# Ranking keys on and above the diagonal, and low key halves masked on VectorE

## The chip, the cores and the metric

One core of a Trainium2 chip runs the whole kernel. The metric is the device time of one execution in microseconds (us). The kernel before takes 602.8 us, the median of 3 runs (602.31 to 603.59).

## The reference

The input x (8 batches of 32 rows by 512 points) is layer-normalised into features. Two graph layers follow, which use four orders of the 512 points of each batch: the points are quantized to ten bits per coordinate, and sorted by a Morton key, by the same key with two coordinates exchanged, and by two Hilbert keys.

```
keys = [_morton_key(q), _morton_key(qt), _hilbert_key(q), _hilbert_key(qt)]
return [jnp.argsort(kk, axis=1) for kk in keys]
...
neigh = gather(feats, inds)             # K = 10 neighbours in each order
scores = einsum('bihd,bjhd->bhij', qh, qh) / sqrt(32); attn = softmax(scores)
fused = einsum('bhij,bjhd->bihd', attn, qh) @ W_lin.T + b_lin
```

After each layer come an instance norm, a leaky relu and a maximum over the neighbours. The result is added to x, and a sigmoid attention and a gated feed-forward network end the kernel. Everything up to the four orders is the prologue in what follows.

## The kernel before, in words

The prologue makes 32 rows of keys (4 orders by 8 batches), each of 512 keys. A point's rank in its row is the number of smaller keys. Keys are numbered so: rows 0 to 7 and 8 to 15 are the two Morton orders, 16 to 31 the two Hilbert orders. 24 of the rows (CMP, line 27) are ranked by TensorE and ScalarE, the last 8 by GpSimd and VectorE.

For a TensorE row, two accumulated matmuls of small contraction form all differences of 128 keys (a tile) with the 512 keys of the row, four tiles to a row (compare, line 1122, into banks 0 to 3 and 4 to 7 in turn). ScalarE applies Sign in place and sums each line into counts (count, line 876). A rank is (511 - sum) / 2 (line 1434). The operands of these matmuls, RA, RB, LA and LB (line 185), are zeroed first (lines 620 and 751); six transfers then write constant rows into them (line 458, semaphore key_rows_in), and the bytes of the keys, cut by VectorE into chunks, go to DRAM and come back as rows (lines 470 and 465, semaphores chunk_out and chunk_in).

For a VectorE row, a row of 512 keys is sent to all partitions (key_rows_of, line 482, 512 KB each, four slots); GpSimd makes the lower differences (line 657) and VectorE compares and sums (line 1427). Its own keys per partition come through split_scratch and two transposes on TensorE (line 1149) into own (line 1417).

The curve's keys are made on VectorE by a loop over nine bits (line 1376). Between them it finishes small parts of the weight folding and, at one bit, the low half of the transposed features (fT_low, line 1367), which TensorE and ScalarE prepare ahead of the comparisons (prepare(0, 0) to prepare(0, 3): transposes, a cast pair, and the z matmuls of centre, line 966). TensorE starts comparing when chunk_in, key_rows_in, z_ready and fT_lo have come (lines 1138 to 1141).

When the ranks are there, VectorE makes one-hot matrices from them (line 1448), TensorE multiplies the features by these (the sort, line 948), and ScalarE and VectorE write the sorted features as a high and a low fp16 half (s_hl). The scores of pass 0 want these halves spread over four heads, each head in its own partitions and zero elsewhere (keys). The high halves of the first pass are masked by ScalarE (masked_high), the low halves of batches 2 and 3 by VectorE (line 1468), and the low halves of batches 0 and 1 go by 16 transfers on SP's queue (heads_in, line 528) into a part of keys that ScalarE has cleared (line 895).

Four passes follow, each of 43 steps in a software pipeline over all engines: scores, maximum, exponential, sums, products. Their spare work (the next pass's sort, its transfers) is put at fixed steps. Each engine's program is written out by hand, runs in order, and waits on semaphores.

Of the kernel before, what the change touches and what calls it, by code (L numbers as in the profile page):

```python
# [20 lines left out]
BH = 4  # L21
# [3 lines left out]
HEADS = 4  # L25
BITS = 10
NT = N // 128
CMP = 3 * B
# [76 lines left out]
def build(nc, d):  # L105
    ctx = ExitStack()
    with ctx:
# [58 lines left out]
        neg_ident = sb("neg_ident", [128, 128], BF16)  # L166
        mx = sb("mx", [128, 2, BH * HEADS], BF16)
# [9 lines left out]
        chunk_words = sb("chunk_words", [128, 192], F32)  # L177
# [34 lines left out]
        key_rows = take(4 * 2 * N).rearrange("p (s a n) -> p s a n", s=4, a=2)  # L212
        low_dif = take(8 * N).rearrange("p (s n) -> p s n", s=8)
        XK, T1, T2, XH = (take(3 * 64).bitcast(I32).rearrange("p (w a j) -> p w a j", w=3, a=2) for _ in range(4))
        T3 = take(4 * 64).bitcast(I32).rearrange("p (c j) -> p c j", c=4)
        split = take(2 * 64).rearrange("p (c j) -> p c j", c=2)
        xyz, xyz_r, xyz_up = (take(3 * 32).rearrange("p (c j) -> p c j", c=3) for _ in range(3))
        xyz_q = take(3 * 32).bitcast(I32).rearrange("p (c j) -> p c j", c=3)
# [8 lines left out]
        chunks_h = chunk_words[:, 128:192].bitcast(BF16).rearrange("p (c j) -> p c j", c=4)  # L227
# [26 lines left out]
        def spread(v, n):  # L254
# [5 lines left out]
            "coords x_in consts masks fold_in operands_zeroed key_rows_in weights first_consts points_in chunk_out chunk_in split_out split_in rows_in0 rows_in1 rows_in2 rows_in3 "  # L260
            "bind_in ffn_w alpha_ready signed hardened bound frep0 frep1 stored "

            "scales_ready scales_psum chunks_done chunks_h_done chunk_h_in split_done own_psum own_ready cmp_ready act_counted low_ready dve_counted ranked "
# [140 lines left out]
        def heads_ready(eng, q):  # L404

            n = BH * q + (BH if q else 2)
            eng.wait_ge(S["sorted_low"], n)
            eng.wait_ge(S["sorted_sb"], 3 * n)
            eng.wait_ge(S["keys_zeroed"], 1 + 8 * (q % 2))
            past(eng, q, "sc_ready")  # L410

        def head_in(eng, q, i):

            m, h = i % M, i // M
            r = slice(C * m + 8 * h, C * m + 8 * h + 8)
            bs, parts = (slice(0, BH), slice(0, 2)) if q else (slice(0, 2), slice(1, 2))
            eng.dma_start(keys[q % 2][r, bs, parts, h, :], s_hl[r, bs, parts, :]).then_inc(S["heads_in"], 16)  # L417
# [11 lines left out]
        Y_BANK = (4, 5)  # L429


        @block.sync
        def _(sp):
# [38 lines left out]
            sp.wait_ge(S["chunk_out"], 16 * 2)  # L472
            operands_in(0, 2 * B, "chunk_in")
# [8 lines left out]
            def key_rows_of(j):  # L482
                i = j - H0
                row = flat[:, N * j:N * j + N]
                sp.dma_start(key_rows[:, i % 4, :, :],
                             bass.AP(row.tensor, row.offset, [[0, 128], [2 * B * N, 2], [1, N]]))\
                    .then_inc(S[f"rows_in{i % 4}"], 16)
# [4 lines left out]
            sp.dma_start(chunk_dram[:, 2 * B * N:].rearrange("c (p j) -> p c j", j=32), chunks_h[:, :, :])\  # L492
                .then_inc(S["chunk_out"], 16)
            sp.wait_ge(S["chunk_out"], 16 * 3)
            operands_in(2 * B, CMP, "chunk_h_in")
            for j in range(H0 + 1, H0 + 4):
                key_rows_of(j)
            for j in range(H0 + 4, 2 * B):
                sp.wait_ge(S["dve_counted"], j - H0 - 3)
# [81 lines left out]
            for i in range(HEAD_DMAS):  # L581
                heads_in(0, i)
# [33 lines left out]
        def _(pool):  # L616
# [6 lines left out]
            link(g.memset(w3bd[:, :, :], 0.0))  # L623
# [7 lines left out]
            g.memset(xq[:, :, BH * ROWS:], 0.0)  # L631
            for k in range(2):
                pool.dma_start(atT[COLS:CONTRACT, k, :], d["c_points"]).then_inc(S["masks"], 16)
            for q in range(len(PASSES)):
                w = BH * OUTS[PASSES[q][1]]
                pool.dma_start(value_dram[q][HEADS, N:N + 16, :], d["c_zero"][:, 0:w]).then_inc(S["z_pad"], 16)


# [10 lines left out]

            pool.wait_ge(S["own_ready"], 1)  # L650

            def lower_differences(j):
                i, slot, half = j - H0, j % 4, j % 2
                pool.wait_ge(S[f"rows_in{slot}"], 16 * (i // 4) + 16)
# [83 lines left out]
        def _(act):  # L738
# [15 lines left out]
            def prepare(q, j):  # L754
# [3 lines left out]
                def sorted_out(b):  # L758
# [11 lines left out]
                    if q and b == 0:  # L770
                        act.wait_ge(S["heads_in"], 16 * HEAD_DMAS * q)
# [44 lines left out]
                elif j == 1:  # L816
# [4 lines left out]
                    nc.scalar.copy(fT[:, 0, :], bank[6][:, :]).then_inc(S["fT_hi"], 1)  # L821
# [36 lines left out]
            for l in range(2):  # L858
                O = OUTS[l]
                act.wait_ge(S["folded"], 2 * l + 1)  # L860
                link(nc.scalar.activation(wfull[l], bank[0][:, 0:O], ACT.Copy, scale=W_SCALE))
# [3 lines left out]
                for b in range(BH):  # L865
                    r = slice(C * b, C * b + C)
                    nc.scalar.copy(wcen[l][r, O * b:O * b + O], bank[1][r, 0:O])
                    nc.scalar.mul(wdif[l][r, O * b:O * b + O], bank[1][r, 64:64 + O], -1.0)
# [796 lines left out]
```

## Time and profile before

| what | value |
|---|---|
| median of the runs | 602.8 us (602.31 to 603.59) |
| the profiled execution | 601.97 us, its span 600.2 us |
| mean granted TensorE clock | 0.935 |
| busy share: TensorE, VectorE, ScalarE, GpSimd | 81%, 79%, 58%, 64% |
| first comparison on TensorE | 36.64 us |
| ranks written | 104.70 us |
| first scores of pass 0 | 134.02 us |

The profile is one execution; times count from the start of its span. The page gives the busy time of each engine, the chain of work that ended last, and groups of instructions by line. PE is TensorE, PEld its weight loads, DVE VectorE, ACT ScalarE, POOL GpSimd, SPq the transfers that SP issues. A granted clock of 1.00 is 2.4 GHz and of 0.5 is 1.2 GHz.

### The profile page before, as it was taken

To read this page: it belongs to the slowest core of one execution; us is meant where nothing else is said; L and a number is where in the kernel's file an instruction comes from. 1 tells how busy PE (TensorE), PEld (TensorE's weight loads), DVE (VectorE), ACT (ScalarE), POOL (GpSimd) and SP (SyncE) were. 2 spreads that over 40 slices of the span, in tenths; PEclk is the share of its full clock that TensorE was granted. 3 is DMA by queue.
4 is the path that set the end of the run, shared out by engine and by line. 5 is a ranking of instruction groups with operands and counts; after the bars stand their busy time and mean duration, and the time that the engine had idled before them with its cause. 6 is when DMAs were issued, how large, how long until landed. Compare 5 with 4: busy or idle time off the path is not lost.

```text
span 600.2 us, 15653 instructions
## 1 busy us (share of the span) xinstructions
PE 488.0 (81%) x5295; PEld 315.2 (53%) x5300; DVE 476.0 (79%) x1533; ACT 346.8 (58%) x741; POOL 381.1 (64%) x460
## 2 busy tenths in 40 slices
PE   1767773658877998799999889999988888888967
PEld 1733331135534665455577566668755455666746
DVE  6888399966999776998877687887899589779751
ACT  7439996663575664646566465556554653654151
POOL 9640398026555888667888866777877978776000
PEclk9979998876999998999999899999995979998988
DMA  3200541237665253138245677726574111110000
GB/s 81 41 19 5 132 140 20 72 91 304 236 222 195 100 121 71 32 114 253 87 105 139 180 232 226 232 64 158 124 224 157 54 35 38 51 44 17 1 0 36
DMA packets 54062, 66.82 MB, mean 111 GB/s; under 512 B 8934, under 2 KB 41626, under 8 KB 53960
## 3 DMA queue, kind: packets, MB, share of 16 engines
q1 hardware_dynamic: 42484, 57.86, 33.1%
q10 hardware_dynamic: 10464, 7.77, 4.1%
q8 instruction: 42, 0.69, 0.5%
q0 software_dynamic: 1040, 0.25, 0.3%
q14 instruction: 32, 0.26, 0.1%
HBM read 36.84 MB, written 21.38 MB: 97 GB/s over the span
## 4 chain that ended last, share of the span: by engine, by line
POOL 50%; issue 20%; DVE 16%; PE 6%; SPq 4%; DMA 2%; ACT 1%; POOLq 1%; DVEq 0%
POOL xq L685 26%; POOL at L703 21%; DVE arena L1427 5%; DVE arena L1448 2%; SPq L417 2%; PE bank L1030 2%; PE bank L1037 1%; POOL arena L720 1%; DMA arena<-split_scratch 1%; POOL arena L657 1%; DVE arena L1388 1%; DVE arena L1385 1%; DVE arena L1386 1%; DVE arena L1383 1%; POOL arena L723 1%
## 5 line engine op out<-in xcount | busy, mean ns | idle before, releaser
L703 POOL TENSOR_TENSOR at<-ex,rs 120x336 f32<-120x336 f32 x172 | 130.5, 759 | 106.7 <-DVE rs L1570 106.4
L685 POOL TENSOR_TENSOR xq<-arena 128x480 f16<-128x480 f32 x172 | 178.0, 1035 | 26.3 <-ACT arena L773 21.1
L902 ACT ACTIVATE ex<-bank 120x336 f32<-120x336 f32 x172 | 77.4, 450 | 162.7 <-PE bank L1183 106.4
L1559 DVE TENSOR_REDUCE mx<-bank 120x16 bf16<-120x336 f32 x172 | 85.4, 497 | 73.0 <-PE bank L1175 71.5
L1195 PE MATMUL bank<-ident,at 120*84 120x120 f32 x688 | 108.5, 283 | 24.4 <-POOL at L703 23.7
L910 ACT COPY atT<-bank 84x480 f32<-84x480 f32 x172 | 95.2, 554 | 21.4 <-PE bank L1195 20.4
L1175 PE MATMUL bank<-arena,xq 128*128 128x84 f16 x1376 | 89.8, 212 | 14.3 <-DMA arena<-arena 8.6
L1195 PEld LDWEIGHTS bank<-ident,at 120*84 120x84 f32 x688 | 71.6, 126 | 55.9 <-POOL at L703 49.5
L1209 PE MATMUL bank<-atT,val 106*32 106x120 f32 (+1 forms) x1376 | 94.3, 288 | 0.9 <-DVE ymax L1584 0.8
L1175 PEld LDWEIGHTS bank<-arena,xq 128*128 128x128 f16 x1376 | 77.0, 103 | 29.4 <-POOL xq L685 10.9
L1563 DVE TENSOR_REDUCE sm<-ex 120x16 f32<-120x336 f32 x172 | 84.6, 492 | 0.0
L1209 PEld LDWEIGHTS bank<-atT,val 106*32 106x32 f32 (+1 forms) x1376 | 50.9, 127 | 33.6 <-issue 32.2
L1167 PE MATMUL bank<-inner_mask,rows_ind 128*128 128x336 bf16 x168 | 56.2, 334 | 11.7 <-ACT ex L902 11.7
L1126 PE MATMUL bank<-arena 128*128 (+1 forms) x187 | 46.9, 397 | 17.0 <-ACT bank L879 11.9
L879 ACT ACTIVATE bank<-bank 128x512 f32<-128x512 f32 x96 | 55.6, 579 | 8.7 <-PE bank L1126 8.7
L1183 PE MATMUL bank<-mx,neg_ident 120*128 120x336 bf16 x172 | 57.1, 332 | 1.1 <-DVE mx L1559 1.1
L1579 DVE BATCH_NORM_STATS2 bst<-bank 128x6 f32<-128x120 f32 (+1 forms) x258 | 55.8, 244 | 0.7 <-PE bank L1209 0.5
L1584 DVE TENSOR_REDUCE ymax<-bank 128x12 f32<-128x120 f32 (+1 forms) x172 | 55.9, 325 | 0.0
L1448 DVE TENSOR_SCALAR arena<-iota,ranks 128x512 f16<-128x512 f16 x160 | 54.2, 406 | 0.2 <-DVE ranks L1434 0.2
L960 PE MATMUL bank<-arena,fT 128*32 128x512 f16 x512 | 41.6, 405 | 13.8 <-DVE arena L1448 11.2
L657 POOL TENSOR_SCALAR arena<-arena,own 128x512 f32<-128x512 f32 x32 | 33.4, 1060 | 28.1 <-DMA arena<-split_scratch 28.1
L1570 DVE RECIPROCAL rs<-sm 120x16 f32<-120x16 f32 x172 | 43.2, 251 | 5.0
(204 smaller groups left out, 630.6 us busy)
## 6 DMA issues: line engine op xcount, KB each, us to landing
perm_scratch<-arena SPq DMA_DIRECT2D x24, 512.0 KB, 3.6
arena<-perm_scratch SPq DMA_DIRECT2D x24, 512.0 KB, 5.4
val<-value_scratch SPq DMA_DIRECT2D x86, 105.0 KB
val<-value_scratch SPq DMA_DIRECT2D x86, 52.5 KB
arena<-split_scratch SPq DMA_DIRECT2D x8, 512.0 KB, 5.3
arena<-arena SPq DMA_DIRECT2D x48, 66.0 KB
value_scratch<-stage ACTq DMA_DIRECT2D x10, 256.0 KB, 5.0
arena<-FX SPq DMA_DIRECT2D x32, 64.0 KB, 2.2
```

Of the source, the lines that this page charges most:

```text
L685: ins = g.tensor_tensor(out, src, cen, ALU.subtract)
L703: g.tensor_tensor(by_head(at[0:ROWS, k, :]), by_head(ex[0:ROWS, k, :]), spread(heads(rs[0:ROWS, k, :]), SPAN), ALU.mult).then_inc(S["a_rea ...
L902: nc.scalar.activation(ex[0:ROWS, k, :], bank[k][0:ROWS, 0:BH * COLS], ACT.Exp, scale=HEAD_SCALE)\
L910: nc.scalar.copy(atT[0:COLS, k, :], bank[2 + k][0:COLS, 0:BH * ROWS]).then_inc(S["aT_sb"], 1)
L1167: nc.tensor.matmul(sc, rows_ind[:, :], msk, start=True, stop=False, skip_group_check=True)
L1175: ins = nc.tensor.matmul(sc[:, COLS * b:COLS * b + COLS], xq[:, k, ROWS * b:ROWS * b + 128], keys[par][:, b, a, :, G * t:G * t + SPAN], st ...
L1183: nc.tensor.matmul(bank[k][:, 0:BH * COLS], neg_ident[0:ROWS, :], spread(mx[0:ROWS, k, :], SPAN), start=False, stop=True, skip_group_check ...
L1195: ins = nc.tensor.transpose(bank[2 + k][0:COLS, ROWS * b:ROWS * b + ROWS], at[0:ROWS, k, COLS * b:COLS * b + COLS], ident[0:ROWS, 0:ROWS])
L1209: ins = nc.tensor.matmul(bank[Y_BANK[k]][r:r + O, c:c + ROWS], val[:, s % SLOTS, O * b:O * b + O], atT[:, k, ROWS * b:ROWS * b + ROWS], st ...
L1448: ins = v.tensor_scalar(perm[:, n % 8, m, :], iota[:, :], ranks[:, r:r + 1], None, ALU.is_equal)
L1559: v.tensor_reduce(heads(mx[0:ROWS, k, :]), score_columns(k), AX.X, ALU.max).then_inc(S["mx_done"], 1)
L1563: v.tensor_reduce(heads(sm[0:ROWS, k, :]), by_head(ex[0:ROWS, k, :]), AX.X, ALU.add).then_inc(S["sum_done"], 1)
```

## The change

TensorE ranks 28 rows instead of 24 (CMP), GpSimd and VectorE the last 4. Of each of these rows only the blocks on and above the diagonal are compared, 512, 384, 256 and 128 columns; ScalarE writes the signs to SBUF, and TensorE sums columns of the off-diagonal blocks against a column of ones for the missing lower blocks (sum_columns); VectorE subtracts these sums before the ranks. The loops of compare and count are written out. The preparation of the features moves from ahead of the comparisons to between rows 16 and 23. The Morton bytes go through DRAM in two halves, each with its own wait. The weight folding takes separate banks for its two layers. The curve's operations are reordered and wait for named operations. The loop over bits starts directly after the statistics of x, and the normalised features FX are made behind the cut of the curve's keys; fT_low comes after the first of VectorE's four rows. GpSimd's transfers of w3bd, b12, c_points and c_zero move behind its masked weights. The transposes of the own keys go to bank 7, at row 16. All low halves of pass 0 are masked by VectorE; the 16 head transfers and the clearing are left out. The diff, cut to its core:

```diff
-CMP = 3 * B
+CMP = 3 * B + 4
...
-        key_rows = take(4 * 2 * N).rearrange("p (s a n) -> p s a n", s=4, a=2)
+        key_rows = take(2 * 2 * N).rearrange("p (s a n) -> p s a n", s=2, a=2)
...
+        FOLD_BANK = (0, 4)
+        FT_BANK = (7, 6, 6, 6)
+        CMP_TILES = ((0,), (1, 3), (2,))
+        FT_AT, Z_AT = 2 * B + 1, 2 * B + 5
...
-            sp.wait_ge(S["chunk_out"], 16 * 2)
-            operands_in(0, 2 * B, "chunk_in")
+                sp.wait_ge(S["chunk_out"], 16 * (m + 1))
+                operands_in(B * m, B * (m + 1), f"chunk_in{m}")
...
-            for i in range(HEAD_DMAS):
-                heads_in(0, i)
...
+            def count(j):
+                if j >= 2:
+                    act.wait_ge(S["col_done"], j - 1)
+                for part, tiles in enumerate(CMP_TILES):
+                    act.wait_ge(S["cmp_ready"], 3 * j + part + 1)
+                    for nt in tiles:
+                        ins = nc.scalar.activation(sign_tile(j, nt), compared(j, nt), ACT.Sign,
+                                                   accum_out=counts[:, NT * j + nt:NT * j + nt + 1])
+                    ins.then_inc(S["act_counted"], 1)
+            for j in range(CMP):
+                count(j)
+                if j == FT_AT - 1:
+                    prepare(0, 0)
+                if j == FT_AT + 1:
+                    prepare(0, 1)
+                if j == Z_AT + 1:
+                    prepare(0, 3)
...
-            v = keys[0][:, 0:2, 1, :, :].rearrange("p b h s -> p b (h s)").bitcast(F32)
-            nc.scalar.copy(v, window(zero_col[:, :], 0, [[0, 2], [0, v.shape[2]]])).then_inc(S["keys_zeroed"], 1)
...
+            def compare(j):
+                for part, tiles in enumerate(CMP_TILES):
+                    if j >= 2:
+                        pe.wait_ge(S["act_counted"], 3 * (j - 2) + part + 1)
+                    for nt in tiles:
+                        for L, R in ((LA, RA), (LB, RB)):
+                            ins = nc.tensor.matmul(compared(j, nt), cols(L, N * j + 128 * nt, 128),
+                                                   cols(R, N * j + 128 * nt, N - 128 * nt), start=(L is LA), stop=(L is LB))
+                    ins.then_inc(S["cmp_ready"], 1)
+            def sum_columns(j):
+                pe.wait_ge(S["act_counted"], 3 * j + 3)
+                for tile in range(1, NT):
+                    for nt in range(tile):
+                        ins = nc.tensor.matmul(column_sums(j, tile), cols(sign_tile(j, nt), 128 * (tile - nt), 128), ones16[:, 0:1],
+                                               start=(nt == 0), stop=(nt == tile - 1))
+                ins.then_inc(S["col_done"], 1)
+            pe.wait_ge(S["chunk_in0"], 16 * 4)
+            pe.wait_ge(S["key_rows_in"], 16 * 6)
+            pe.wait_ge(S["fold_taken"], 4)
+            for j in range(CMP):
+                if j == B:
+                    pe.wait_ge(S["chunk_in1"], 16 * 4)
+                if j == 2 * B:
+                    pe.wait_ge(S["split_in"], 16)
+...
+                    pe.wait_ge(S["chunk_h_in"], 16 * 4)
+                compare(j)
+                if j >= 2:
+                    sum_columns(j - 2)
+                if j == FT_AT:
+                    pe.wait_ge(S["own_ready"], 1)
+                    prepare(0, 0)
+                if j == Z_AT:
+                    pe.wait_ge(S["fT_lo"], 1)
+                    prepare(0, 1)
+                    prepare(0, 2)
+            sum_columns(CMP - 2)
+            sum_columns(CMP - 1)
...
+                if i == 0:
+                    dve.wait_ge(S["fT_hi"], 1)
+                    fT_low(0)
+            dve.wait_ge(S["act_counted"], 3 * CMP)
+            dve.wait_ge(S["col_done"], CMP)
...
+            link(v.tensor_tensor(counted[:, :, 1:NT], counted[:, :, 1:NT],
+                                 column_sums(0, 1, 3 * CMP).rearrange("p (j n) -> p j n", n=NT - 1), ALU.subtract))
...
-                        if q == 0 and b >= 2:
+                        if q == 0:
```

## Rows read from the trace of the kernel before

**Rows 1.** The page's chain that ended last, by engine.
```profile
POOL 50%; issue 20%; DVE 16%; PE 6%; SPq 4%; DMA 2%; ACT 1%; POOLq 1%; DVEq 0%
```

**Rows 2.** ScalarE's timeline: start us, length us, operation, what ended its idle time.
```profile
39.96 0.58 ACT L879 ACTIVATE bank<-bank 128x512 f32<-128x512 f32 x1 [7.13 <-PE bank L1126]
40.55 0.59 ACT L879 ACTIVATE bank<-bank 128x512 f32<-128x512 f32 x1
...
98.96 0.57 ACT L879 ACTIVATE bank<-bank 128x512 f32<-128x512 f32 x1
```

**Rows 3.** Groups by line, 0 to 140 us: count, busy us, mean ns.
```profile
L1126 PEld LDWEIGHTS bank<-arena 128*128 (+1 forms) x192 | 19.2, 101 | 44.0 <-issue 29.8
L765 ACT COPY arena<-bank 128x512 f32<-128x512 f32 x4 | 2.3, 581 | 6.1 <-PE bank L960 6.1
L902 ACT ACTIVATE ex<-bank 120x336 f32<-120x336 f32 x3 | 1.4, 450 | 6.2 <-PE bank L1183 6.2
```

**Rows 4.** Stretches: busy us per engine, then granted clock, DMA share, GB/s.
```profile
36.20:42.60 6.40, 5.96 (x15) 2.18 (x16) 5.75 (x28) 2.49 (x8) 5.64 (x15) 0.53 0.00 0
42.60:63.60 21.00, 15.49 (x67) 6.41 (x66) 15.60 (x79) 20.66 (x69) 0.00 (x0) 1.00 0.08 18
```

**Rows 5.** TensorE's timeline of the comparisons.
```profile
36.64 7.90 PE L1126 MATMUL bank<-arena 128*128 128x512 bf16 x23 [4.43 <-DVE fT L1368]
...
60.17 1.89 PE L1126 MATMUL bank<-arena 128*128 x8 [0.61 <-ACT bank L879]
```

**Rows 6.** Timeline of the first preparation, ScalarE and TensorE.
```profile
27.19 0.61 ACT L813 CAST cen<-FX 128x512 f16<-128x512 f32 x1
...
28.50 0.79 PE L971 MATMUL bank<-wcen,cen 128*128 128x128 f32 x2
...
31.65 0.56 PE L972 MATMUL bank<-wdif,FX 128*128 128x128 f32 x2
```

**Rows 7.** Timeline: zeroing on ScalarE, transfers issued on SP's queue.
```profile
2.04 10.52 ACT L751 COPY arena<-zero_col 128x6144 f32<-128x6144 f32 x2
...
12.75 2.03 SPq L458 DMA_DIRECT2D arena<-in_c_key_rows  x6
18.50 0.96 SPq L470 DMA_DIRECT2D chunk_scratch<-chunk_words  x2
26.39 1.14 SPq L465 DMA_DIRECT2D arena<-chunk_scratch  x4
58.47 0.38 SPq L476 DMA_DIRECT2D split_scratch<-arena  x1
```

**Rows 8.** Line 470 (the key bytes written to DRAM): issue to landing.
```profile
DMA to landing us min/median/max: 2.4/4.9/7.4
```

**Rows 9.** VectorE's timeline: one bit of the curve, first and next start.
```profile
42.74 0.19 DVE L1379 TENSOR_SCALAR arena<-arena 128x64 int32<-128x64 int32 x1
...
45.77 0.20 DVE L1379 TENSOR_SCALAR arena<-arena 128x64 int32<-128x64 int32 x1
```

**Rows 10.** Timeline: first lower differences on GpSimd, ranks made on VectorE.
```profile
66.21 3.57 POOL L657 TENSOR_SCALAR arena<-arena,own 128x512 f32<-128x512 f32 x4 [24.37 <-DMA arena<-split_scratch]
...
104.70 0.21 DVE L1434 TENSOR_SCALAR ranks<-counts 128x96 f32<-128x96 f32 x1
```

**Rows 11.** Line 485 (the rows of 512 KB): issue to landing.
```profile
DMA to landing us min/median/max: 4.5/5.3/9.7
```

**Rows 12.** Timeline of the sort's end and the first scores.
```profile
120.35 11.77 SPq L417 DMA_DIRECT2D arena<-arena  x16
...
124.17 1.16 DVE L1468 TENSOR_SCALAR arena<-arena,headmask 128x528 f16<-128x528 f16 x4
124.89 0.59 ACT L765 COPY arena<-bank 128x512 f32<-128x512 f32 x1 [1.58 <-PE bank L960]
134.02 0.74 PE L1175 MATMUL bank<-arena,xq 128*128 128x84 f16 x8 [4.90 <-DMA arena<-arena]
135.91 0.45 ACT L902 ACTIVATE ex<-bank 120x336 f32<-120x336 f32 x1 [3.38 <-PE bank L1183]
```

More of the change, by code:

```diff
@@ L866, in _ @@
                     r = slice(C * b, C * b + C)
[L867 to L885 removed]
+                    nc.scalar.copy(wcen[l][r, O * b:O * b + O], parts[r, 0:O])
+                    nc.scalar.mul(wdif[l][r, O * b:O * b + O], parts[r, 64:64 + O], -1.0)
+                nc.scalar.copy(bias[l][:, :], parts[0:1, 128:256]).then_inc(S["fold_taken"], 1)
+            root(2)
+            def count(j):
[15 more added lines that the diff above has]
+                    prepare(0, 3)
             def clear_keys(par, part):
@@ L1114, in _ @@
                     .then_inc(S["folded"], 1)
-            pe.wait_ge(S["fold_taken"], 4)
-            pe.wait_ge(S["consts"], 16 * 3)
-            for j in range(3):
-                prepare(0, j)
-            def compare(j, i4):
-                freed(pe, j, "act_counted")
-                for nt in range(NT):
-                    for L, R in ((LA, RA), (LB, RB)):
-                        ins = nc.tensor.matmul(bank[i4 + nt][:, :], cols(L, N * j + 128 * nt, 128), cols(R, N * j, N),
-                                               start=(L is LA), stop=(L is LB))
-                ins.then_inc(S["cmp_ready"], 1)
@@ L1392, in _ @@
                     v.tensor_tensor(wv_lo[l][:, :], wfull[l], wback[l], ALU.subtract).then_inc(S["folded_low"], 1)
-                if bit == 6:
-                    dve.wait_ge(S["fT_hi"], 1)
-                    fT_low(0)
+            last = 0
+            for bit in range(BITS - 1, 0, -1):
+                low = (1 << bit) - 1
+                m0 = high_bit(0, bit)
+                if last:
+                    marked(last)
+                m1 = high_bit(1, bit)
+                if bit < BITS - 1:
+                    y2 = mark(v.tensor_tensor(swap, either, mask[2], XOR))
+                marked(m0)
+                h0 = mark(v.scalar_tensor_tensor(H[0], mask[0], low, H[0], AND, XOR))
+                if bit < BITS - 1:
+                    marked(y2)
+                    last = mark(v.scalar_tensor_tensor(H[2], swap, 2 * low + 1, H[2], AND, XOR))
+                    marked(last)
+                m2 = high_bit(2, bit)
+                marked(h0)
+                x = mark(v.tensor_tensor(mix, H[0], H[1], XOR))
+                marked(x)
+                o = mark(v.tensor_tensor(either, mix, mask[1], OR))
+                marked(o)
+                h0 = mark(v.scalar_tensor_tensor(H[0], either, low, H[0], AND, XOR))
+                y1 = mark(v.tensor_tensor(swap, either, mask[1], XOR))
+                marked(m2)
+                marked(h0)
+                x = mark(v.tensor_tensor(mix, H[0], H[2], XOR))
+                marked(y1)
+                last = mark(v.scalar_tensor_tensor(H[1], swap, low, H[1], AND, XOR))
+                marked(x)
+                o = mark(v.tensor_tensor(either, mix, mask[2], OR))
+                between(bit)
+                marked(o)
+                h0 = mark(v.scalar_tensor_tensor(H[0], either, low, H[0], AND, XOR))
+                marked(h0)
+            marked(last)
+            link(v.tensor_tensor(swap, either, mask[2], XOR))
+            link(v.scalar_tensor_tensor(H[2], swap, low, H[2], AND, XOR))
             link(v.tensor_tensor(H[1], H[1], H[0], XOR))
```

211 lines of the change are left out of this document (101 added, 110 removed).

## The prediction

> **What bounds the kernel now.** I read the page's chain first: GpSimd holds half of the span [rows 1], all of it in the four passes behind 134 us, which the change leaves alone. The prologue ahead of them is one line of work, and a microsecond saved there is taken off the end, since the passes wait for nothing outside. So I read the timelines of the prologue for what ends last at each join. Four joins matter. The comparisons start at 36.64 us, when VectorE's fT_low lets TensorE go [rows 5]. ScalarE then counts 24 rows of four tiles without a real break, from 39.96 to 99.5 us, one tile every 0.59 to 0.60 us [rows 2]. VectorE's own eight rows end still later, and the ranks are written at 104.70 us [rows 10]. After the sort, the first scores stand 4.90 us waiting for head transfers that SP issued from 120.35 to 132.12 us, and start at 134.02 [rows 12].
>
> **The change, part by part.** All times below are in the profiled execution (601.97 us, span 600.2); the median of the runs is 0.83 us above it, and the forecast is given on that median.
>
> *Start of the comparisons.* fT_low no longer stands ahead of them; the first half of the key bytes does. SP issued the write of these bytes at 18.50 us and could go on only at 26.39 [rows 7], though a landing of line 470 takes 2.4 at best and 7.4 at worst [rows 8]. Ahead in SP's queue are six transfers of long constant rows (issued from 12.75), one partition a row. They now wait for zeroing that is a sixth longer (10.52 us on ScalarE, so 1.75 us more), and are themselves a sixth longer: with some 10 us between their issue and 26.39, about 1.6 us more. I take 26.4 + 1.75 + 1.6 - 0.4 for half the bytes = 29.4 for SP's next issue. The issue of four transfers is 1.14 us, and a landing at least 2.2 (the 2.4 of rows 8 is nearest): the first comparison at T = 32.7. Bounds: if the rows go faster because GpSimd's small transfers no longer run beside them, 26.4 and T = 29.8; if the landing is like the median 4.9 of rows 8, T = 35.4. The weight folding, in two sets of banks now, is done earlier than this and hidden.
>
> Here a rule of the Trainium skill speaks against the halves ("DMA: Bandwidth & Descriptors", section "Queues, rings and completion order"): an engine's count on a semaphore lands only after all earlier writes of that engine. By it the first half can't be ready before the constant rows beside it, as in my sum; without it the 2.4 us would stand, and rival 1 would be the sum.
>
> *First two rows.* TensorE starts at 1.2 GHz: its granted clock was 0.53 over the first 6.4 us of comparisons and 1.00 after that [rows 4]. A matmul of 512 columns took 7.90 / 23 = 0.34 us over this mix and 1.89 / 8 = 0.236 at full clock [rows 5]; at half clock that is 0.43. A row is now 2 x (512 + 384 + 256 + 128) = 2560 columns, five of the old eight matmuls: 2.1 us slow, 1.2 fast. Three rows are compared in the slow 6.4 us, and row 2 can't be counted before sum_columns(0), which stands behind compare(2). So ScalarE starts row 2 at T + 7.0 = 39.7.
>
> *Counting.* A tile of 512 takes 0.60 us from start to start. The exponential over 336 columns takes 0.450 us and a copy of 512 takes 0.581 [rows 3], 0.74 ns a column. Tiles of 512, 384, 256 and 128 then take 0.60 + 0.51 + 0.42 + 0.32 = 1.86 us a row, against 2.41. The 26 rows left are 48.4 us: 88.1. The sums per row on TensorE are six weight loads with a matmul of one column, which the trace doesn't show; a load is 0.10 us [rows 3], so 0.6 at most, nothing at least where loads hide under other matmuls. I take 0.4. TensorE then has 1.2 + 0.4 and hand-offs, 1.7 to 1.85 us a row beside ScalarE's 1.86: just hidden. If a sum cost its full load plus a hand-off each, see rival 2.
>
> *Moved preparation.* On ScalarE the cast pair, the cast of fT and the copy of z with its issue now stand between counts: 0.61 each for four of them [rows 6], and about 0.4 for the issue: 2.9 us, 91.0. On TensorE the z matmuls took from 28.50 to 32.21, 3.7 us [rows 6]; behind compare(21) they hold up sum_columns(20), for which ScalarE waits. With a lead of 3.7 us in counted rows and 3.7 + 1.2 + 0.4 + 0.9 us to that sum, ScalarE stands 2.6 us: 93.6. Bounds 0 (the lead is larger than worked out) and 3.7.
>
> *Tail.* The last sums 0.6, a subtraction 0.2 and the ranks 0.21 [rows 10]: the ranks are written by 94.6 against 104.9, a gain of 10.3 us.
>
> *What must not be late.* The curve: a bit takes 3.03 us from 42.74 to 45.77 [rows 9], 14 operations of which ten wait for the one before; at 0.255 with a wait and 0.125 without, that adds up. The new order has as many operations, but I count five full waits and nine short steps, 2.4 us. With 5.5 us less over nine bits, 2.2 from the start moved up, and fT_low gone, split's write at 58.47 [rows 7] comes at some 49.5. The curve's bytes then land at about 63, when TensorE comes to row 16 (T + 30); 2 us later still costs ScalarE under 1. VectorE's four rows: own keys at 63.5, the first row by 68.5, a stand for fT_low until ScalarE has passed row 18 (73), then three rows of about 4.4 with GpSimd ahead at 3.57 a row [rows 10]. Only two slots are left, so the last row of keys is issued when the second is counted and lands 5.3 us later [rows 11]: all done at 88, 5 us before ScalarE. The worst landing, 9.7, on two rows would put it at 97, 3 us late. GpSimd's moved transfers fall into its 24.37 us of idle time [rows 10]; the ones now behind the fold are wanted only after the comparisons.
>
> *Masks.* Four more masks each for batches 0 and 1 take 1.16 us a batch on VectorE [rows 12], 2.4 us with their waits, between one-hots that the sort needs. The head transfers and the clearing go (the clearing was off the path). Scores could then start at about 130.8, 3.2 us earlier in the old times. But ScalarE is next: its last batch's copy, at 124.89, waits for TensorE's sort [rows 12], which I put 1.7 us later (an estimate: 2.4 less about 0.7, as TensorE had sorts queued behind those one-hots). ScalarE was idle 3.38 us ahead of the first exponential at 135.91 [rows 12], thus ready at 132.53; it is now ready at 134.2, and the exponential gains 1.7. Bounds: 3.2 if nothing of the delay reaches ScalarE, 1.0 (3.38 - 2.4) if all of it does. SP's queue is freed of 11.77 us, so value loads come no later.
>
> **Sum.** 10.3 + 1.7 = 12.0 us. Span 588.2, profiled 590.0, median 590.8.
>
> **The rivals.**
>
> 1. *The first half lands in 2.4 us.* For it: rows 8 have that landing. Against it: two transfers share that semaphore, and SP stood until 26.39 all the same. SP goes on at 21, the constant rows become the limit, T = 28 and the gain 4.7 more, cut to about 3 since row 16 then waits for the curve: 588.
>
> 2. *TensorE becomes the bound at full clock.* For it: my 1.85 is almost 1.86, three waits a row break its stream, and one-column matmuls behind a full load are in no row. With 0.1 us more for each of the six, a row takes 2.3 us: 26 x 0.44 = 11.4 more, less 2.6 that the z stall then repeats: 599.6. Against it: loads ran beside matmuls before, 19.2 us within the matmuls' time [rows 3].
>
> 3. *VectorE's rows end last*, through two late landings as above: 594.
>
> 4. *The clock falls back (slower).* The place is the compare loop. If TensorE's breaks between three small groups a row keep it at 1.2 GHz, a row costs 2.1 + 0.8 = 2.9 to 3.0 us on TensorE, and 26 rows take 28 us more: 619. It decides from about 2.3 us a row on. For it: the 0.53 that it starts with [rows 4]. Against it: with the old loop it was busy 1.89 of 2.41 us and had 1.00 [rows 4, 5]; the new one is busier. The skill has a rule for it ("TensorE: Matmul & The Clock Gate", section "A second HAM failure mode: psum-queue depth-cycling"): short idles between groups of matmuls that cycle through PSUM make the clock go back and forth. By that rule the time would be rival 4's; the 21 us at 1.00 with such breaks in rows 4 are against it.
>
> 5. *No gain arrives*: the passes shift against transfers or clock and give back what the prologue won, 602.
>
> **How the numbers follow.** Chances: forecast 0.60, rival 1 0.10, rival 2 0.11, rival 3 0.08, rival 4 0.06, rival 5 0.05. The forecast's own range is T's 29.8 to 35.4, the z stall's 0 to 3.7 and the masks' 1.0 to 3.2: not all at one end, 586.5 to 595. To leave out no more than two in ten it is widened to 584.5 to 598, which takes in rivals 1 and 3. This measurement tells no change from one of about 0.2%, 1.2 us. Slower is rival 4 and a little of 2; the same a part of 5 and 2; faster all the rest: 0.88, 0.06 and 0.06.
>
> **What would show it.** Right: the first comparison near 33 us; ScalarE's tiles of one row start to start in 1.86 us, with one break of 2 to 3 us near row 22; VectorE's last comparison before ScalarE's last count; ranks near 94.6; the first scores 26 us after them, with no transfer ahead, and ScalarE's table load ending last before the first exponential. Wrong: a granted clock near 0.5 through the counting, ScalarE idle at each row for TensorE (rival 2), ranks released by VectorE's rows (rival 3), or passes longer than the 466 us from 134.0 to the end.

## The result, and the profile after

The changed kernel takes 589.7 us (median of four runs, 587.4 to 590.2); the kernel before, beside it, took 603.2. The ratio is 0.9765, with a 95% interval of 0.973 to 0.980. The profiled execution took 589.47 us, span 587.7, 12.5 us less than the span before. The forecast was 590.8 in a range of 584.5 to 598, a gain of 12.0 us; the two medians differ by 13.5. The total was right to 1.1 us, but several of its terms were not: one wait that it had put at nothing cost about 8 us, and other terms were too big by more than that.

In the page's chain GpSimd still holds the most, 48% where it was 50% [rows 1].

The ranks are written from 92.40 us on, where the kernel before wrote them from 104.70 [rows 10]: 12.3 us. TensorE's timeline of the changed kernel shows how that stretch went (start, length, operation, idle time before and what ended it; line 1156 compares, 1165 sums columns, 1179 transposes the split words):

```profile
30.41 6.17 PE L1156 MATMUL bank<-arena 128*128 128x512 bf16 x24 [6.47 <-DMA arena<-chunk_scratch]
...
57.30 0.29 PE L1165 MATMUL bank<-ones,at 128*128 128x1 bf16 x6
57.52 0.34 PE L1179 MATMUL bank<-ident,ex 64*128 64x64 f32 x2
65.63 2.32 PE L1156 MATMUL bank<-arena 128*128 128x512 bf16 x8 [7.78 <-DMA arena<-chunk_scratch]
...
67.95 2.29 PE L1156 MATMUL bank<-arena 128*128 128x512 bf16 x8
```

The comparisons start at 30.41, against 36.64 before [rows 5]. Fifteen more rows follow, and then TensorE stands for 7.78 us: row 16 is the first that needs the bytes of the curve. Row 15's comparisons were done at 57.3 and TensorE was ready for row 16 at 57.9, not at the 62.7 that the prediction worked with. The six sums of a row take 0.29 us.

ScalarE's timeline: one row of tiles (512, 384, 128 and 256 columns) and the start of the next, then the start of row 15 and the first tile behind the wait, that of row 16:

```profile
44.96 0.75 ACT L912 ACTIVATE at<-bank 128x512 bf16<-128x512 f32 x1
...
45.53 0.65 ACT L912 ACTIVATE at<-bank 128x384 bf16<-128x384 f32 x1
...
45.99 0.45 ACT L912 ACTIVATE at<-bank 128x128 bf16<-128x128 f32 x1
...
46.24 0.56 ACT L912 ACTIVATE at<-bank 128x256 bf16<-128x256 f32 x1
...
46.60 0.79 ACT L912 ACTIVATE F<-bank 128x512 bf16<-128x512 f32 x1
...
58.08 1.02 ACT L912 ACTIVATE at<-bank 128x512 bf16<-128x512 f32 x1
...
68.12 0.60 ACT L912 ACTIVATE F<-bank 128x512 bf16<-128x512 f32 x1 [7.84 <-PE bank L1165]
```

Starts are what to read here, as the recorded lengths of such operations overlap: 0.57, 0.46, 0.25 and 0.36 us, together 1.64 us a row with no idle time between. ScalarE sets the pace of a row, and it is faster than the 1.86 of the forecast. Then it stands with TensorE. The 7.84 us printed there count from a recorded end; by the starts, row 16 could have begun at 59.72 (58.08 + 1.64) and began at 68.12, so the wait cost 8.4 us.

SP's queue shows why the bytes came late, and the windows what the clock did (columns as in [rows 4]):

```profile
51.53 0.38 SPq L505 DMA_DIRECT2D split_scratch<-zT  x1
53.36 0.62 SPq L509 DMA_DIRECT2D ex<-split_scratch  x1
54.02 0.60 SPq L514 DMA_DIRECT2D arena<-split_scratch  x1
54.67 0.46 SPq L522 DMA_DIRECT2D chunk_scratch<-chunk_words  x1
55.17 0.63 SPq L524 DMA_DIRECT2D chunk_scratch<-chunk_words  x1
61.45 1.14 SPq L494 DMA_DIRECT2D arena<-chunk_scratch  x4
```

```profile
40.00:57.90 17.90, 16.60 (x154) 9.13 (x152) 12.88 (x65) 17.90 (x89) 8.18 (x17) 1.00 0.22 36
57.90:65.60 7.70, 0.00 (x0) 0.00 (x0) 4.25 (x9) 2.39 (x13) 3.57 (x4) 0.63 0.39 83
65.60:70.20 4.60, 4.57 (x27) 2.55 (x28) 0.00 (x0) 2.08 (x9) 2.10 (x4) 0.50 0.52 159
```

The write of the curve's bytes (lines 522 and 524) stands behind the 512 KB of key rows (line 514); SP goes on 6.3 us after it, at 61.45, and the reads into the operands take until 65.6. The chain of work that ended last runs through both: 6.26 us for the write, 3.26 for the reads, then row 16. The granted clock was 1.00 through the comparisons, fell during the wait, and was 0.50, the 1.2 GHz level, for the first rows behind it, which took 2.3 us each where 1.25 is the length at 2.4 GHz (36.56 to 37.81, for one).

The end of the counting on VectorE, and the sort's end on ScalarE and TensorE:

```profile
88.01 0.08 DVE L1503 DVE_READ_ACCUMULATOR arena<-arena,own 128x1 f32 x1
92.13 0.24 DVE L1514 TENSOR_TENSOR counts<-counts,bank 128x84 f32<-128x84 f32 x1 [4.04 <-PE bank L1165]
92.40 0.22 DVE L1517 TENSOR_SCALAR ranks<-counts 128x112 f32<-128x112 f32 x1
...
118.86 0.47 PE L1214 MATMUL bank<-arena,xq 128*128 128x84 f16 x8
...
121.08 1.28 ACT L938 ACT_TABLE_LOAD   x1 [0.43 <-ACT ymax L823]
122.38 0.45 ACT L938 ACTIVATE ex<-bank 120x336 f32<-120x336 f32 x1
```

VectorE's rows are done at 88.0 and it waits 4.04 us for the last sums of the columns. Behind the ranks, the first scores wait for no transfer now, and the first exponential follows ScalarE's own table load without a break: 29.98 us after the start of the ranks, against 31.21 before (135.91 [rows 12] less 104.70 [rows 10]). That is 1.2 us from the masks. From the first scores (118.86) to the end of the span it is 468.8 us, where 466.2 was the time before; from the first exponential to the end of the span it is 465.3 us, against 464.3.

### The profile page after: what moved, and what is told of

Its sections match the earlier page's. It is cut to its first block, busy times and chain, and to the rows that moved or that the text cites. A ratio compares the mean times of both kernels' runs of the same rounds, so it can differ in the third digit from the quotient of the medians.

```text
span 587.7 us, 15693 instructions
## 1 busy us (share of the span) xinstructions
PE 484.1 (82%) x5500; PEld 318.7 (54%) x5500; DVE 455.2 (77%) x1511; ACT 336.1 (57%) x772; POOL 362.7 (62%) x444
## 4 chain that ended last, share of the span: by engine, by line
POOL 48%; issue 19%; DVE 15%; PE 9%; ACT 5%; DMA 2%; SPq 1%; POOLq 1%; ACTq 0%; DVEq 0%
POOL xq L714 25%; POOL at L732 20%; DVE arena L1531 3%; ACT F L912 1%; ACT at L912 1%; PE bank L1066 1%; PE bank L1073 1%; DMA chunk_scratch<-chunk_words 1%; PE bank L1234 1%; POOL arena L749 1%; PE bank L996 1%; DVE curve_masks L1422 1%; PE bank L1156 1%; DVE sm L1646 1%; PE bank L1214 1%
## 5 line engine op out<-in xcount | busy, mean ns | idle before, releaser
L1214 PE MATMUL bank<-arena,xq 128*128 128x84 f16 x1376 | 88.8, 211 | 10.6 <-POOL xq L714 4.5
L1156 PE MATMUL bank<-arena 128*128 128x512 bf16 (+1 forms) x224 | 42.5, 328 | 17.8 <-DMA arena<-chunk_scratch 14.2
L1205 PEld LDWEIGHTS bank<-inner_mask,rows_ind 128*128 128x128 bf16 x168 | 16.4, 98 | 44.9 <-issue 23.8
L1156 PEld LDWEIGHTS bank<-arena 128*128 128x128 bf16 x224 | 17.7, 105 | 36.9 <-issue 11.0
```

The costliest lines, as they stand in the source:

```text
L1156: ins = nc.tensor.matmul(compared(j, nt), cols(L, N * j + 128 * nt, 128), cols(R, N * j + 128 * nt, N - 128 * nt), start=(L is LA), stop=( ...
L1205: nc.tensor.matmul(sc, rows_ind[:, :], msk, start=True, stop=False, skip_group_check=True)
L1214: ins = nc.tensor.matmul(sc[:, COLS * b:COLS * b + COLS], xq[:, k, ROWS * b:ROWS * b + 128], keys[par][:, b, a, :, G * t:G * t + SPAN], st ...
```

## The experiments

Theory A: the ranks, and with them the gain, are set by when the curve's bytes reach row 16. Rival B, the prediction's own view: ScalarE's counting sets them, from the start T onward, and the bytes have room. Up to the ranks the kernel repeats well: two pairs of profiled executions share their prologue, and their ranks stand at 104.70 and 104.22 (before, e1) and at 92.40 and 92.30 (changed, e2). From the ranks to the end the fourteen profiled executions of this study took 492.5 to 502.1 us, in no order that goes with the edits. So where the ranks stand is read from the traces; the ratios carry an interval of 0.3 to 0.6 per cent to either side.

**e1, the masks alone, and e2, the prologue alone.** e1 gives the kernel before the new masks (`if q == 0:` in place of `if q == 0 and b >= 2:`, without `heads_in(0, i)` and the clearing of keys); e2 takes them out of the changed kernel.

> The kernel before with the masks alone: VectorE masks the low keys of all four batches, SP's 16 head transfers and the clearing of keys are gone, the prologue is the old one. Theory (the masks shorten ranks to first exponential by what the changed kernel's trace shows, 31.0 - 29.8 = 1.2 us): 1.2 us faster than before, 602.0 against 603.2, with the ranks at 104.9 as before. Rival (the 1.0 us by which the passes of the changed kernel are longer belongs to the masks, not to the prologue): within 0.3 us of before.

> The changed kernel with the head transfers, the clearing and the masks of batches 2 and 3 alone put back as before; the prologue is the new one. Theory (the ranks are written 12.3 us earlier and the rest is unchanged): 12.3 us faster than before, 591, first scores about 31 us after the ranks. Rival (the passes' extra 1.0 us belongs to the prologue): 11.3 us faster, 592.

e1: ratio 0.9986 (0.9954 to 1.0018). e2: 0.9793 (0.9752 to 0.9835). The ranks stand at 104.22 in e1, at 92.30 in e2. The first exponentials of e1 and then of e2:

```profile
132.47 1.28 ACT L907 ACT_TABLE_LOAD   x1 [0.43 <-ACT ymax L797]
133.76 0.45 ACT L907 ACTIVATE ex<-bank 120x336 f32<-120x336 f32 x1
```

```profile
118.74 1.28 ACT L933 ACT_TABLE_LOAD   x1 [0.43 <-ACT ymax L816]
123.35 0.45 ACT L933 ACTIVATE ex<-bank 120x336 f32<-120x336 f32 x1 [3.33 <-PE bank L1216]
```

With the masks the table load ends last; without them ScalarE stands 3.33 us for scores that wait for head transfers. From the ranks it is 29.5 us in e1 and 31.05 in e2: the masks give 1.1 us (changed kernel against e2) to 1.7 (e1 against before). In the end time e1's 0.14% can't be told from none. Nearly all of the gain is the prologue's. Where the extra 1.0 us in the passes belongs can't be told; it is smaller than the scatter there.

**e3, the curve's bytes first.** SP's order behind the curve is changed, so that the write stands ahead of both reads, 64 KB of split words and 512 KB of key rows (shortened):

```
 sp.dma_start(split_dram ...)                    # split words out
+sp.wait_ge(S["chunks_h_done"], 1)
+sp.dma_start(chunk_dram ..., chunks_h ...)      # curve's bytes out, two parts
 sp.wait_ge(S["split_out"], 16)
 sp.dma_start(split_rows ...)
-key_rows_of(H0)
-sp.wait_ge(S["chunks_h_done"], 1); sp.dma_start(chunk_dram ..., chunks_h ...)
 sp.wait_ge(S["chunk_out"], 16 * 4)
 operands_in(2 * B, CMP, "chunk_h_in")
+key_rows_of(H0)
```

> The changed kernel with SP's order behind the curve changed: the write of the curve's bytes goes ahead of the reads of the split words, and the 512 KB of key rows go last, behind the operands' reads. Theory A (the ranks wait for the curve's bytes at row 16: TensorE was there at 57.9 us and got them at 65.6): bytes written at 53, landed by 55.5, read into the operands by 58 to 60; TensorE stands 0 to 2 us there in place of 7.8, the ranks come 5.5 to 7.5 us earlier, 85 to 87, and the time is 582 to 584. Rival B (ScalarE's counting sets the ranks, as the prediction had it, and row 16 is hidden): ranks at 92.6 still, 589.5. Rival C (VectorE's four rows, which get their keys later, take the place of the bytes): ranks at 90 to 92, 587 to 589.

Ratio 0.9704 (0.9655 to 0.9753). SP, TensorE, ScalarE and VectorE:

```profile
53.07 0.38 SPq L518 DMA_DIRECT2D chunk_scratch<-chunk_words  x1
53.49 0.65 SPq L520 DMA_DIRECT2D chunk_scratch<-chunk_words  x1
...
55.49 1.15 SPq L494 DMA_DIRECT2D arena<-chunk_scratch  x4
...
59.69 1.26 PE L1155 MATMUL bank<-arena 128*128 128x512 bf16 x8 [1.83 <-DMA arena<-chunk_scratch]
...
61.12 0.60 ACT L911 ACTIVATE F<-bank 128x512 bf16<-128x512 f32 x1 [1.82 <-PE bank L1164]
...
85.36 0.22 DVE L1516 TENSOR_SCALAR ranks<-counts 128x112 f32<-128x112 f32 x1
```

The two writes land in 1.8 and 2.0 us in place of 4.9 and 6.3 and are issued 1.6 us earlier. The bytes are there at 59.7 in place of 65.6, and the ranks move from 92.40 to 85.36, as A has it. B is out. The clock stayed up, and row 16 took 1.26 us in place of 2.32: the 7.0 us of ranks are 5.9 from the bytes and 1.1 from the clock. The median, 585.5, is above the 582 to 584 expected, within the scatter behind the ranks. VectorE's rows ended at 82.0, before ScalarE, which puts C out.

**e4, 24 compared rows.** `CMP = 3 * B` in place of `3 * B + 4`: the blocks below the diagonal are saved, but the four rows stay on VectorE.

> The changed kernel with 24 compared rows as before in place of 28, so that only the blocks below the diagonal are saved; VectorE and GpSimd keep their eight rows, with two key slots. Theory (VectorE's rows, 3.6 us each on GpSimd and 4.4 on VectorE, end last by far): ScalarE has counted by about 85, VectorE's eight rows end at 100 to 106, the ranks come at 100 to 106 and the time is 597 to 603. Rival (the rows on VectorE are hidden and the saved blocks alone bring the gain): ranks by 87 to 93, 584 to 590.

Ratio 0.9995 (0.9961 to 1.0028): no gain. ScalarE had counted by 80.8; VectorE's eight rows ended last:

```profile
70.79 0.69 DVE L1402 TENSOR_TENSOR fT<-bank,fT 128x512 f16<-128x512 f32 x1 [7.87 <-ACT fT L852]
...
100.40 1.10 DVE L1501 SCALAR_TENSOR_TENSOR arena<-arena,own 128x512 f32<-128x512 f32 x1 [1.84 <-POOL arena L684]
...
104.78 0.21 DVE L1515 TENSOR_SCALAR ranks<-counts 128x96 f32<-128x96 f32 x1
```

So in this form the saved blocks are worth nothing without the rows that they make room for. But part of VectorE's lateness is e4's own: it stood 7.87 us for fT_low behind its first row, and 6.8 us in three waits for GpSimd, which waited for key rows in the two slots that are left of four. How soon eight rows would end with four slots and fT_low ahead of them wasn't tried.

**e5, the curve in its old order.** The loop over the bits waits for each operation again (`link(...)` in place of the counted `mark` and `marked`).

> The changed kernel with the curve's operations in their old order, each waiting for the one before. Theory A (the curve's bytes end the wait at row 16 and so set the ranks): nine bits at 3.03 us in place of 2.44 are 5.3 us more; the bytes come at 71 in place of 65.6, the ranks at 98 in place of 92.6, and the time is 5.3 us over the changed kernel's, a ratio to before of 0.985. Rival B (the prediction's step: the bytes have room until row 16 and cost ScalarE under 1 us when they are late by 2): ranks at 92.6 to 95, ratio 0.977 to 0.98.

Ratio 0.9859 (0.9818 to 0.9900). The split words go out at 56.45 in place of 51.53, the bytes reach row 16 at 68.99 in place of 65.63, and the ranks stand at 95.83 in place of 92.40. The ranks moved with row 16 to a tenth, 3.4 us for 3.4. The expected 5.3 was too much: the split words went out 4.9 us later, and SP's wait for the written bytes was 4.5 us in place of 6.3; why it was shorter is not shown.

**e6 and e9, the start alone.** Both were to bring the first write of bytes (line 499, 7.3 us to landing) out from behind the constant rows. e6 cuts each row into 28 runs of 1 KB in one transfer; e9 sends the part of the constant rows that the first eight rows of keys need where all stood, and the rest later (shortened):

```
e6: bass.AP(src.tensor, src.offset, [[0, count], [0, CMP], [1, N // 2]])
e9: constant_rows(0, B, "key_rows_in")   ... operands_in(...) ...   constant_rows(B, CMP, "key_rows_late")
```

> The changed kernel with the six sends of constant rows cut into 28 pieces of 1 KB a row (the same words, repeated), so that they no longer lie on a few of the DMA engines. Theory A (the start T is set by the write of the first bytes, 7.3 us behind those rows, but the ranks by the curve's bytes): that write lands in about 2.4 us, the first comparison comes at about 25.5 us in place of 30.4, TensorE stands 12 us at row 16 in place of 7.8, the ranks stay at 92.6 and the ratio at 0.9765. Rival B (the prediction's sum, in which T counts one to one): ranks at 87.7, ratio 0.968. Rival C (many small pieces take longer than few long ones): T is 30.4 or later, ratio 0.977 or more.

> The changed kernel with the constant rows sent in two parts: those of the first eight rows (8 KB each) where all stood, the others behind the reads of the first sixteen rows' bytes. Theory A (the first write of bytes waits behind the data of the constant rows, and the ranks wait for the curve's bytes, not for the start): that write lands in 2 to 4 us in place of 7.3, the first comparison comes at 25 to 27 us in place of 30.4, TensorE stands 11 to 13 us at row 16, and the ranks stay at 92.6: ratio 0.9765. Rival B (the start counts one to one, as in the prediction's sum): ranks at 88 to 89, ratio 0.969. Rival C (the write is slow for another reason than those rows): the first comparison at 30 or later.

SP and TensorE of e6, then of e9:

```profile
19.79 0.42 SPq L500 DMA_DIRECT2D chunk_scratch<-chunk_words  x1
28.15 1.14 SPq L495 DMA_DIRECT2D arena<-chunk_scratch  x4
...
31.84 4.38 PE L1157 MATMUL bank<-arena 128*128 128x512 bf16 x23 [7.91 <-DMA arena<-chunk_scratch]
...
65.65 2.31 PE L1157 MATMUL bank<-arena 128*128 128x512 bf16 x8 [8.19 <-DMA arena<-chunk_scratch]
```

```profile
19.79 0.41 SPq L503 DMA_DIRECT2D chunk_scratch<-chunk_words  x1
21.61 1.12 SPq L498 DMA_DIRECT2D arena<-chunk_scratch  x4
...
25.77 5.85 PE L1161 MATMUL bank<-arena 128*128 128x512 bf16 x24 [1.79 <-ACT bias L907]
...
64.42 2.32 PE L1161 MATMUL bank<-arena 128*128 128x512 bf16 x8 [8.15 <-DMA arena<-chunk_scratch]
```

e6 failed in its means: the start is 1.4 us later. Its write still took 8.3 us to land. The windows from 21.6 to 25.0 us, of the changed kernel and of e6 (the last figures are the clock, the DMA share and GB/s):

```profile
21.60:25.00 3.40, 2.34 (x28) 2.10 (x26) 3.19 (x22) 0.97 (x7) 0.00 (x0) 1.00 0.08 17
```

```profile
21.60:25.00 3.40, 2.33 (x28) 2.08 (x26) 3.19 (x22) 0.98 (x7) 0.00 (x0) 1.00 0.14 21
```

The share of DMA engines at work is 0.08 and 0.14, about one of sixteen and two: the short runs stayed on few engines. The Trainium skill has a rule that I overlooked ("DMA: Bandwidth & Descriptors", section "Why a DMA increments its semaphore by 16 and not by 1"): the number of engines follows from the outermost dimension longer than one. By that rule, four of the six transfers, with two or three copies of a row, couldn't be spread by cutting the inner dimension; the two shares agree with that.

e9 did it: the write lands in 1.8 us and the first comparison comes at 25.77, 4.6 us earlier. Yet the ranks are at 91.14, only 1.3 us earlier, and that is what the bytes at row 16 gained themselves (64.42 against 65.63, as SP's queue was a little quicker). e6, with a start 1.4 us late, has its ranks at 92.61. The ratios are 0.974 (0.9689 to 0.9792) for e6 and 0.9723 (0.9678 to 0.9767) for e9. In this kernel T counts for nothing by itself.

**e7, the clock held up.** 27 matmuls whose sums nobody reads, while TensorE waits at row 16.

> The changed kernel with 27 matmuls of 512 columns, whose sums nobody reads, while TensorE waits at row 16 (6.4 us at 0.236 each), ahead of its wait for the curve's bytes. Theory (part of what the wait costs is the clock: granted 0.50 for the two rows behind it, 2.3 us each in place of 1.25): the clock stays at 1.00, the first row behind the wait takes 1.25 us and the ranks come 1.0 to 2.1 us earlier, 90.5 to 91.6, a ratio of 0.973 to 0.975. Rival (those two slow rows are hidden behind ScalarE, which had its cast pair to do): ranks within 0.4 us of 92.6.

```profile
57.88 6.00 PE L1183 MATMUL bank<-arena 128*128 128x512 bf16 x26 [0.39 <-DVE own L1496]
65.87 1.26 PE L1156 MATMUL bank<-arena 128*128 128x512 bf16 x8 [2.00 <-DMA arena<-chunk_scratch]
...
91.55 0.22 DVE L1520 TENSOR_SCALAR ranks<-counts 128x112 f32<-128x112 f32 x1
```

Row 16 takes 1.26 us at full clock and the ranks come 0.85 us earlier, with bytes 0.24 later: the clock was worth 0.85 to 1.1 us of what the wait cost, at the low end of the 1.0 to 2.1 expected, and the rival (within 0.4 us of 92.6) is out. The ratio, 0.9758 (0.9702 to 0.9813), can't show as little.

**e8, where the signs go.** The kernel before, its signs written as bf16 to SBUF (`signs[j % 2]`) in place of back into PSUM. The edit also writes the loop of count out.

> The kernel before with ScalarE's signs written as bf16 to SBUF in place of back into PSUM, and its count loop written out. Theory (the new rows are faster than predicted because of where the signs go): a tile of 512 from start to start in 0.57 us in place of 0.60, so 96 tiles end 3 us earlier. Rival (the destination makes no difference, and the prediction's price of a column and of a start was wrong): 0.60 still. By both the ranks stay at 104.9 and the time as before, as VectorE's eight rows end last.

Two tiles of 512 in e8, one after the other:

```profile
52.26 0.59 ACT L883 ACTIVATE stage<-bank 128x512 bf16<-128x512 f32 x1
...
52.83 0.60 ACT L883 ACTIVATE stage<-bank 128x512 bf16<-128x512 f32 x1
```

It is 0.57 us from start to start for most tiles, where it was 0.60. Four such starts would make about 0.12 of the 0.22 us by which a row came out shorter than predicted. Which of the two edits did it is not shown: in the kernel before, line 879 has 96 register operations (FUSED_REGOPS) of 46 ns on ScalarE's queue, one for each tile, and the loop written out has none. The Trainium skill remarks that an ACTIVATE into PSUM is faster than one into SBUF ("ScalarE: Activation LUTs", section "Step-by-step: what each stage is for"). The tiles to SBUF were the shorter ones here, but with the register operations gone as well, so this pair doesn't test the remark. The tiles didn't end 3 us earlier, as expected: at row 10, where TensorE waits for the split words, ScalarE's next tile came 4.10 us after the one before, in place of 1.77 in the kernel before, and the last tile starts at 99.14, where it was 98.96 [rows 2]. The ranks stand at 104.71, behind VectorE's rows.

**e10, e11 and e12, the parts together.** e10 is e3 and e9, with most of the feature preparation moved into the wait at row 16. e11 moves z there too. e12 is e10 with 18 unread matmuls in the first part of that wait.

> The early start, the curve's bytes first (as in e3), and the preparation of the features moved into the wait at row 16: the cast pair and the copy of fT stand behind row 15 on ScalarE and fT's transposes ahead of row 16 on TensorE, the two z groups behind rows 18 and 20, fT_low ahead of VectorE's rows. Theory A (now the bytes at 59.7 and 12 rows of 1.64 set ScalarE's end, with 1.2 + 0.6 us of its preparation inside the wait): ScalarE ends at 82, ranks at 82.5 to 83.5, time 580 to 581.5, ratio 0.965. Rival (VectorE's four rows, which ended at 82.0 in e3 and now stand behind fT_low, end last): ranks at 82.5 to 84 with VectorE's last row as what releases them.

> As e10, but with all of the preparation inside the wait: z's matmuls ahead of row 16 on TensorE and z's copy behind row 15 on ScalarE; the own keys go through a bank of row 16. Theory A: nothing is left between ScalarE's rows 16 to 27, which start at 60 to 60.5 and end at 80.0; VectorE's rows end last at 81 to 82.5, ranks 81.5 to 83, time 579 to 581. Rival (z's matmuls and the wait for own keys make row 16 late, at 61.5 or more): ranks at 83 to 84.5, no better than e10.

> e10 with 18 matmuls of 512 columns, whose sums nobody reads, in TensorE's 5.0 us ahead of the split words' transposes at row 16 (4.2 us at 0.236 each). Theory (e10 lost the clock in that wait: its first row behind it took 2.32 us and ScalarE stood 3.18 us): row 16 takes 1.25 us, ScalarE stands 2.1 us or less, ranks at 83.3 to 83.8 in place of 84.5, ratio 0.958 against 0.960. Rival (the extra matmuls make the transposes of the split words late, or the clock has nothing to do with it): ranks at 84.5 or later.

Row 16 on TensorE, in e10, e11 and e12:

```profile
59.75 2.32 PE L1159 MATMUL bank<-arena 128*128 128x512 bf16 x8 [1.31 <-DMA arena<-chunk_scratch]
```

```profile
61.30 2.32 PE L1158 MATMUL bank<-arena 128*128 128x512 bf16 x8 [0.39 <-DVE own L1497]
```

```profile
51.39 4.05 PE L1182 MATMUL bank<-arena 128*128 128x512 bf16 x18
...
59.74 2.31 PE L1159 MATMUL bank<-arena 128*128 128x512 bf16 x8 [1.93 <-DMA arena<-chunk_scratch]
```

The ranks stand at 84.33, 85.35 and 84.42; the ratios are 0.9598 (0.9555 to 0.9641), 0.9643 (0.9595 to 0.9691) and 0.9669 (0.9621 to 0.9718). e10 beats both kernels, at 580.2 us. It gained 1.0 us of ranks on e3 where 2 to 3 were expected: with the earlier start TensorE now stands longer at row 16, and the row behind the stand is slow, 2.3 us. Its rival is out: VectorE's rows ended at 81.3, and VectorE then waited 2.74 us for TensorE's sums. In e11 the z matmuls, which wait for fT to pass through ScalarE and VectorE, and the own keys behind them made row 16 itself 1.6 us late, as its rival has it; the ranks came later still than the 83 to 84.5 that the rival gave. e12 failed in its means: its clock was 0.96 from 56.4 to 59.7 and yet 0.50 from 59.7 to 62.5, as without the extra work, so it doesn't show what the clock costs e10. What would have held it there wasn't tried. The ratios of these three differ by less than their scatter behind the ranks; by the ranks, e10 and e12 are equal.

## Why the prediction was right, and where it was not

- *What bounds the kernel.* Right: a microsecond in the prologue is about one at the end. Ranks 12.3 us and masks 1.2 us, less 1.0 in the passes, make the 12.5 of the span. Over the runs it holds as far as their scatter lets one see: with ranks 8.9, 19.3, 20.3 and 20.4 us ahead of the kernel before (e5, e3, e12, e10), the ratios give times 8.5, 17.9, 20.0 and 24.3 us shorter.
- *Start T, 32.7.* Measured 30.41, inside its bounds. Its reason held, the first bytes wait behind the constant rows (7.3 us), and e9 shows it: with 8 KB rows ahead it is 1.8. The Trainium skill's rule quoted for it agrees with these two numbers. Rival 1, a landing in 2.4 us, is out. But the 1.6 us more for longer rows didn't come: from the issue of the first row to SP's next step it took 12.9 us, where it was 13.6 before.
- *First rows.* Row 2 started at T + 6.3 in place of T + 7.0. The first three rows took 6.17 us, about the 2.1 each that the prediction had for the 1.2 GHz level; but the trace gives a granted clock of 1.00 from 30.4 to 36.6, so the reason for their length stays open.
- *Counting, 1.86 us a row.* A term that was too big: 1.64. Over 26 rows that is 5.7 us less. The prediction's own prices add up to 1.83. The price of a column was taken as 0.74 ns, and the four starts give 0.83; the fixed part was taken as 0.22 us, and they leave 0.14. e8 has tiles as short, by the destination of the signs or by the loop written out; the rest is not explained.
- *The step that failed: "The curve's bytes then land at about 63, when TensorE comes to row 16 (T + 30); 2 us later still costs ScalarE under 1."* Both sides of that race were off, in opposite directions. TensorE came at 57.9, 4.8 us earlier, because T and the rows were shorter. The bytes came at 65.6, 2.6 us later: 2.0 because the split words went out at 51.53 in place of 49.5, the rest because from there it took 14.1 us where the step had left 13.5. In those 14.1 us the write stood behind two reads in its own queue; without them, in e3, it took 8.2 (51.51 to 59.69). ScalarE lost 8.4 us, for which the sum had nothing: about 7.3 of waiting and 1.1 because row 16 ran at the lower clock (2.32 us against 1.26 in e3). The trace before had a hint of it: at row 10, where TensorE waits for the split words, ScalarE's tiles stand 1.77 us apart in place of 0.60, in the stretch that the prediction read as counted "without a real break".
- *z's stall, 2.6 us.* About 0.9, by the starts. The z matmuls took 2.0 us at full clock, not the 3.7 of [rows 6].
- *VectorE's rows, done at 88.* Measured 88.0; but e3, with the same rows done at 82.0, shows that this figure hung on the bytes as well. VectorE then waited 4.04 us for TensorE, so rival 3 is out.
- *Masks, 1.7 us.* 1.1 to 1.7, with the table load last, as worked out.
- *Rival 2* is out: TensorE's sums took 0.29 us a row. *Rival 4* is out for the counting: the clock was 1.00 from 40.0 to 57.9, with a break at every hand-off, so the Trainium skill's rule cited with it doesn't show here; the clock fell only where TensorE stood for microseconds. *Rival 5* is out: the gain arrived, less 1.0 us.
- *A sign of being wrong that came.* The passes from the first scores on took 468.8 us, more than the 466 named. Against the ranks the first scores came 2.9 us earlier than before, but the first exponential only 1.2, as the table load is next; that makes 1.6 of the 2.7 us, and the 1.0 behind it is not explained.

In sum, by the starts on ScalarE from row 2 on: 36.7 + 26 x 1.64 + 2.7 (preparation) + 8.4 (bytes) + 0.9 (z) = 91.4, and the last sums, the subtraction and the ranks take 1.2 and bring it to 92.6. Against the forecast's 94.6, errors of -2.3 (T), -0.7 (row 2), -5.7 (rows), -0.2 (preparation) and -1.7 (z), -10.6 together, met +8.4 (bytes) and +0.2 (the last sums). That the total came out within 1.1 us is luck: large errors of opposite sign cancelled.

## What to carry to other kernels

When several terms are shortened, work out again who comes first at each later join: a transfer that had room before the change is what everything waits for after it. Price a write by what stands ahead of it in its own queue, and put small writes that others wait for ahead of large reads that nobody needs yet; that one reordering (e3) was worth 7.0 us of ranks, where the whole change was worth 12.3. And an early start is worth only what the next join lets through (e9: 4.6 us won, 1.3 kept).

## What was not expected of the hardware

- A tile of 512 columns with its sum takes 0.57 us from start to start with bf16 signs to SBUF in a loop written out, and 0.60 in place in PSUM in a loop with a register operation of 46 ns a tile. Which of the two makes the difference is open.
- Six transfers of long constant rows, 336 KB in all (12 rows of 28 KB), held up a small write, which took 7.3 us to land, while about one DMA engine in sixteen was at work (21.6 to 25.0 us); cutting the rows into 1 KB runs made it 8.3.
- The clock held 1.00 over e3's waits of 0.93 and 1.83 us at row 16 and over e7's of 2.00, but fell at the end of e12's, with waits of 1.01, 0.39 and 1.93. What tells these apart is open.
